# Four attentions in one kernel: another order of products in a turn, centred weights, a later division

### What is the reference?

```python
# attentions of layers 0, 1 and 3: 12 heads of 16 columns; layer 1 normalises q and k per head,
# layer 3 adds a second, "quantum" attention with one head
attn = softmax(q @ k.T * 16 ** -0.5)
h = layernorm(h + (attn @ v) @ w_proj)

# feed-forward of layer 1: 12 heads of 64 columns
qkv = x @ qkv_w + qkv_b
q, k = layernorm(q, q_norm_w, q_norm_b), layernorm(k, k_norm_w, k_norm_b)   # over the 64 columns
o = softmax(q * 64 ** -0.5 @ k.T) @ v
h = layernorm(h + (masked_gates[..., None] * o) @ proj_w + proj_b)

# attention of layer 2: q and k orthonormalised (QR), squared dot products mixed over heads
mixed = conv_w @ concat(attn_g, attn_g) + conv_b
h = layernorm(h + (softmax(mixed) @ v) @ proj_w.T + proj_b)
```

### Which lines change?

In `attention`, TensorE's turn projects the values of the next tile and the output of the previous one after the probabilities' product, and VectorE adds the previous output after the division. In the second attention, VectorE takes the mean over each 64-column group off the weights of queries and keys of the third attention, one eighth of the columns in each turn; ScalarE and GpSimd split them then. The third attention is written out without a hardware loop; the tokens' high and low parts are made once, in the stage before; squares and scaling read PSUM, the turned heads have two buffers. The fourth attention has two buffers for exponents and products and divides one tile later. In its core:

```diff
                         for c in range(2):
                             pool.wait_ge(s["wh"], c + 1)
-                            pool.tensor_tensor(w_qkvl[:, c], w_qkv[:, c], w_qkvh[:, c], ALU.subtract).then_inc(s["wl"], 1)
+                            pool.tensor_tensor(w_qkvl[:, c, VALUES:], w_qkv[:, c, VALUES:], w_qkvh[:, c, VALUES:],
+                                               ALU.subtract).then_inc(s["wl"], 1)
                             pool.wait_ge(s["wl"], c + 1)
...
+                @block.gpsimd
+                def _(pool):
+                    if head_norm:
+                        for i in range(TILES):
+                            cols = slice(i * SLICE, (i + 1) * SLICE)
+                            pool.wait_ge(s["wh"], 3 + i)
+                            pool.tensor_tensor(w_qkvl[:, :, cols], w_qkv[:, :, cols], w_qkvh[:, :, cols],
+                                               ALU.subtract).then_inc(s["wl"], 1)
+                        pool.wait_ge(s["wl"], 2 + TILES)
+
                 @block.tensor
...
-                        if ahead > 0:
-                            project_values(i + 1)
                         if ahead > 1:
                             project_heads(i + 2)
-                        if not first:
-                            project_output(i - 1)
                         at_least(pe, s["pt"], i + 1)
                         at_least(pe, s["vcopy"], i + 1)
                         for h in range(H):
@@ -605,6 +614,10 @@
                                 last = pe.matmul(PS[r, QVB, 0:D], QFT[r, :], X[r, i, :], start=True, stop=True,
                                                  skip_group_check=True)
                             last.then_inc(s["qv"], 1)
+                        if ahead > 0:
+                            project_values(i + 1)
+                        if not first:
+                            project_output(i - 1)
...
                             values_out(i + 1)
+                        if head_norm:
+                            cols = slice(i * SLICE, (i + 1) * SLICE)
+                            act.wait_ge(s["wcent"], i + 1)
+                            act.activation(w_qkvh[:, :, cols], w_qkv[:, :, cols], ACT.Copy).then_inc(s["wh"], 1)
 
...
                             dve.tensor_tensor(xi, o, xi, ALU.add).then_inc(s["added"], 1)
+
+                    def centre_weights(i):
+
+                        st = Steps(dve, s["wsum"], 2, i)
+                        part = w_qkv[:, :, i * SLICE:(i + 1) * SLICE].rearrange("p c (h d) -> p c h d", d=WD)
+                        st.link(dve.tensor_reduce(wmean[:], part, AX.X, ALU.add))
+                        st.link(dve.tensor_scalar(wmean[:], wmean[:], 1.0 / WD, None, ALU.mult))
+                        dve.tensor_tensor(part, part, spread(wmean[:], WD), ALU.subtract).then_inc(s["wcent"], 1)
...
-                            add_output(i - 1)
+                        if head_norm:
+                            centre_weights(i)
                         dve.wait_ge(s["pv"], i + 1)
                         at_least(dve, s["yt"], i)
                         dve.tensor_tensor(Y[:].rearrange("p (h d) -> p h d", d=HD),
                                           PS[:, YB, 0:D].rearrange("p (h d) -> p h d", d=HD),
                                           spread(rinv[:], HD), ALU.mult).then_inc(s["yn"], 1)
+                        if not first:
+                            add_output(i - 1)
                         if quantum:
+                            at_least(dve, s["added"], i)
                             dve.wait_ge(s["qv"], i + 1)
...
-                        own(pool, done, i * 2 + 2)
-
-                    def stage(i):
-                        stage_parts(i, xq, k["qk"], k["xts"])
-                        stage_parts(i, xv, k["v"], k["xtv"])
-
-                    stage(0)
-                    with pool.Fori(1, TILES) as i:
-                        stage(i)
-
                 @block.tensor
                 def _(pe):
                     landed(pe, "w_proj", "w_projb")
 
...
+                        ts = slice(i * P, (i + 1) * P)
+                        terms = [(c, u, v) for c in range(2) for u, v in ((XH, w_qkvh), (x_low, w_qkvh), (XH, w_qkvl))]
                         for m, (c, u, v) in enumerate(terms):
-                            last = pe.matmul(PS[:, bank, 0:HB], u[:, c, :], v[:, c, block * HB:(block + 1) * HB],
+                            last = pe.matmul(PS[:, bank, 0:HB], u[0:KB, c, ts], v[:, c, block * HB:(block + 1) * HB],
                                              start=(m == 0), stop=(m == len(terms) - 1))
                         return last
 
                     def project(i):
-                        own(pe, k["xts"], i * 2 + 2)
-                        own(pe, k["cent"], i)
-                        for b in range(4):
-                            last = product(b, xq, b)
-                        last.then_inc(k["qk"], 1)
+                        if i < TILES:
+                            at_least(pe, k["scaled"], i)
+                            for b in range(4):
+                                last = product(b, i, b)
+                                if b % 2 == 1:
+                                    last.then_inc(k["qk"], 1)
 
                     def project_values(i):
-                        own(pe, k["xtv"], i * 2 + 2)
-                        own(pe, k["expin"], i)
-                        own(pe, k["added"], i - 1)
-                        for b in range(2):
-                            last = product(6 + b, xv, 4 + b)
...
-                    def turn(i, first, last_turn):
-                        if not last_turn:
-                            project(i + 1)
...
+                    project(0)
+                    project_values(0)
+                    project(1)
+                    for i in range(TILES):
...
-                        if not first:
+                        if i > 0:
                             turn_output(i - 1)
                             project_output(i - 1)
-                        own(pe, k["pt"], i + 1)
+                        pe.wait_ge(k["pt"], i + 1)
...
-                        if not last_turn:
-                            project_values(i + 1)
...
+                        project_values(i + 1)
+                        project(i + 2)
+                    turn_output(TILES - 1)
+                    pe.wait_ge(k["added"], TILES - 1)
+                    project_output(TILES - 1)
...
                     def square(i):
-                        act.wait_ge(k["cent"], i + 1)
-                        act.activation(SW[:], CW[:].rearrange("p h d -> p (h d)"), ACT.Square).then_inc(k["sq"], 1)
+                        if i < TILES:
+                            for j in range(2):
+                                act.wait_ge(k["qk"], 2 * i + j + 1)
+                                at_least(act, k["var"], 2 * i + j - 1)
+                                act.activation(SW[:, j * 2 * HB:(j + 1) * 2 * HB].rearrange("p (b n) -> p b n", b=2),
+                                               PS[:, 2 * j:2 * j + 2, 0:HB], ACT.Square).then_inc(k["sq"], 1)
...
+                    for i in range(TILES):
                         act.wait_ge(k["expin"], i + 1)
                         act.activation(S[:], S[:], ACT.Exp, scale=WD ** -0.5).then_inc(k["expd"], 1)
...
+                        if i > 0:
+                            output_out(i - 1)
+                        values_out(i + 1)
+                        affine(i + 1)
+                        square(i + 2)
+                    output_out(TILES - 1)
...
-                    def take(i):
-                        st = Steps(dve, k["take"], 2, i)
-                        dve.wait_ge(k["qk"], i + 1)
-                        qk = PS[:, 0:4, 0:HB].rearrange("p b (h d) -> p b h d", d=WD)
-                        cw = CW[:].rearrange("p (b h) d -> p b h d", b=4)
-                        mean = wm[:].rearrange("p (b h) -> p b h", b=4)
-                        st.link(dve.tensor_reduce(mean, qk, AX.X, ALU.add))
-                        st.link(dve.tensor_scalar(wm[:], wm[:], 1.0 / WD, None, ALU.mult))
-                        dve.tensor_tensor(cw, qk, spread(mean, WD), ALU.subtract).then_inc(k["cent"], 1)
-                        st.end()
-
-                    def prepare(i, adding=False):
-                        st = Steps(dve, k["prep"], 3 + ROOT_STEPS, i)
-                        dve.wait_ge(k["sq"], i + 1)
-                        st.link(dve.tensor_reduce(wv[:], SW[:].rearrange("p (h d) -> p h d", d=WD), AX.X, ALU.add))
-                        if adding:
-                            add_output(i - 2)
-                        st.link(dve.tensor_scalar(wv[:], wv[:], 1.0 / WD, LN_EPS, ALU.mult, ALU.add))
-                        rsqrt(dve, st, wr[:], wv[:], wt[:])
-                        st.link(dve.tensor_tensor(QKW[:].rearrange("p (h d) n -> p h (d n)", d=2), CW[:], spread(wr[:], WD), ALU.mult))
```

(203 more changed lines are left out.)

45 lines of the change are left out of this document (21 added, 24 removed).

### What did one profiled run look like?

One profiled execution on the slowest core, in us unless ns is written; L12 is line 12 of the kernel. 1 busy time (PEld: TensorE's weight loads), 2 busy tenths in 40 slices (PEclk: granted clock), 3 DMA queues, 4 the chain that ended last, 5 costly groups with the idle time before them and its releaser, 6 DMA issues. The chain is left out here.

```text
span 1421.9 us, 28938 instructions
## 1 busy us (share of the span) xinstructions
PE 904.6 (64%) x11939; PEld 768.9 (54%) x11939; DVE 830.3 (58%) x1870; ACT 365.2 (26%) x619; POOL 127.8 (9%) x79
## 2 busy tenths in 40 slices
PE   6984529648776600000007649999999599479995
PEld 6663417547776400000006538988989366468885
DVE  1446585466776269989963524445443455645655
ACT  0115312112332210000002117565553121034331
POOL 1001020010110000000000011122110000021210
PEclk9566665566998855555555559999999555589998
DMA  5300020000000120000010202111100000110000
GB/s 166 73 3 1 0 60 4 2 0 3 0 0 1 45 44 0 0 0 0 0 44 2 79 0 79 39 39 39 39 0 0 2 3 3 68 67 34 34 0 23
DMA packets 18108, 35.44 MB, mean 25 GB/s; under 512 B 7054, under 2 KB 13463, under 8 KB 17818
## 3 DMA queue, kind: packets, MB, share of 16 engines
q1 hardware_dynamic: 14588, 31.36, 7.1%
q10 hardware_dynamic: 3424, 2.71, 0.6%
HBM read 30.92 MB, written 3.15 MB: 24 GB/s over the span
## 5 line engine op out<-in xcount | busy, mean ns | idle before, releaser
L1209 PE MATMUL PS<-w_lasting,qr_tok 128*96 128x128 f32 x16 | 5.1, 420 | 247.7 <-POOL DT L1197 247.7
L1209 PEld LDWEIGHTS PS<-w_lasting,qr_tok 128*96 128x96 f32 x16 | 3.1, 199 | 248.7 <-issue 247.9
L1688 DVE TENSOR_TENSOR moe_hl<-moe_hf,moe_hh 128x512 fp32r<-128x512 f32 x96 | 91.6, 965 | 73.3 <-ACT moe_hh L1671 73.3
L1645 PE MATMUL PS<-moe_wl,moe_hh 128*128 128x192 f32 x384 | 105.6, 275 | 0.0
L1645 PE MATMUL PS<-moe_wh,moe_hl 128*128 128x192 f32 x384 | 105.5, 275 | 0.0
L1645 PE MATMUL PS<-moe_wh,moe_hh 128*128 128x192 f32 x384 | 105.3, 274 | 0.0
L1671 ACT ACTIVATE moe_hf<-PS,w_lasting 128x512 f32<-128x512 f32 x96 | 67.4, 702 | 54.1 <-PE PS L1564 34.5
L1645 PEld LDWEIGHTS PS<-moe_wh,moe_hh 128*128 128x128 f32 x384 | 74.1, 193 | 0.6
L1645 PEld LDWEIGHTS PS<-moe_wl,moe_hh 128*128 128x128 f32 x384 | 74.1, 193 | 0.6
L1645 PEld LDWEIGHTS PS<-moe_wh,moe_hl 128*128 128x128 f32 x384 | 74.1, 193 | 0.0
L1671 ACT ACTIVATE moe_hh<-PS,w_lasting 128x512 fp32r<-128x512 f32 x96 | 67.4, 702 | 0.0
(11 more groups left out here) (345 smaller groups left out, 2516.3 us busy)
## 6 DMA issues: line engine op xcount, KB each, us to landing
raw<-in_moe_w SPq DMA_DIRECT2D x8, 768.0 KB, 4.4
raw<-in_moe_w SPq DMA_DIRECT2D x8, 576.0 KB, 5.3
raw<-in_gu SPq DMA_DIRECT2D x6, 768.0 KB, 4.4
raw<-in_down SPq DMA_DIRECT2D x6, 384.0 KB, 4.9
w_w_qkv<-in_w_qkv SPq DMA_DIRECT2D x1, 1728.0 KB
patches<-in_patches ACTq DMA_DIRECT2D x2, 768.0 KB, 9.4
patches<-in_patches SPq DMA_DIRECT2D x2, 768.0 KB, 13.3
heads_there<-qr_tok SPq DMA_DIRECT2D x4, 384.0 KB, 2.4
```

What stands on the lines that cost most here:

```text
L1209: last = pe.transpose(PS[0:KC, DB, c * P:(c + 1) * P], D2[:, i, c * KC:(c + 1) * KC], ident[:])
L1645: last = pe.matmul(PS[:, 4 + 2 * half + t // 2, (t % 2) * D:(t % 2 + 1) * D], h[:, half, f, t * P:(t + 1) * P], w[:, f, :], start=(m == 0) ...
L1688: dve.tensor_tensor(hL[:, half, f, :], hF[:, f % 2, :], hH[:, half, f, :], ALU.subtract).then_inc(k["low"], 1)
```

### How fast was the old version?

| | before |
|---|---|
| median of three runs | 1416.71 us |
| profiled execution | 1423.7 us |
| span of its core | 1421.9 us |
| mean granted TensorE clock | 0.724 |
| PE busy | 904.6 us (64%) |
| PEld busy | 768.9 us (54%) |
| DVE busy | 830.3 us (58%) |
| ACT busy | 365.2 us (26%) |
| POOL busy | 127.8 us (9%) |

### Did it help?

The kernel now needs 0.65% more time.

The changed kernel takes 1425.11 us against 1416.86 us (18 runs of each, side by side): ratio 1.0065, 95% interval 1.0044 to 1.0086, so slower by about 9 us where 28 us less were forecast. The profiled execution spans 1427.9 us, at a mean granted clock of 0.714, a share of full speed (0.724 before).

What follows compares the result with a forecast made beforehand. The prediction took VectorE's work to bound the third attention, a serial chain the fourth, and busy TensorE the 16-column ones. Its terms summed as 1416.7 - 18 - 8 - 2 = 1388.7 us, say 1389 us, range 1362 to 1405.

Steps and rivals of the forecast that it cites:

- it can only change the clock. I put 2 us on it: 16-column attentions: TensorE is already busy 19.38 of 20 us, so reordering its products removes hardly any wait; 2 us gained.
- The case that the prediction named against itself: 16-column attentions: split dense products keep the clock at 0.50, about 15 us each, kernel 1434 us; over 1% slower: 0.05.
- 8 x 1.7 = 14 us, and some 4 us more: Third attention: turns fall from 17.91 to 16.2 us, and the start loses staging and first centring; 18 us gained in sum.
- the loop through VectorE, ScalarE and TensorE: Third attention: affine step and scores, no longer hidden behind centring, leave about half of VectorE's 3.7 us a turn.
- 17.91 us: Third attention before the change: one turn's length, from one affine step of ScalarE to the next.
- 8 x 0.95 = 8 us: Fourth attention: TensorE's waits of 0.48 us for the divided output and 0.47 us for its copy go; 8 us gained.
- 1.3 us were estimated: Second attention: centring the weights costs VectorE some 1.3 us a turn, behind TensorE.

### Why was the prediction wrong?

**Main cause: TensorE's new order of products in the 16-column attentions keeps it at its lower clock.** The prediction gave this order 2 us of gain, and the price of a lower clock to a case with little chance. With the whole order undone, and all else of the change kept, the kernel took 0.9933 of the time before, with it 1.0065: 1.3%, some 19 us. With the order undone the first attention's stage took 100.4 us instead of 114.2, the last one's 104.4 us instead of 115.6. In the new order TensorE is busy 53.93 of 55 us in the first attention's turns, so its clock sets the turn; in the old one it was busy 47.60 us and made more products. With values, heads and output projected in a row, the granted clock was 0.75 over most of the first attention's turns (0.62 in the profiled execution of before); with small products put between them it was 0.50, the lower level of 1.2 GHz, in every kernel measured that has the new order. The first attention's span from first to last turned probabilities was 51 to 58 us in the four kernels with the old order of products and 61 to 63 us in the four with the new; the last attention's 55 to 67 us and 68 to 69 us. The profiled executions are no exceptions: over the whole kernel the granted clock was 0.711 to 0.722 in all 42 executions of the kernels with the new order, and 0.724 to 0.743 in the 62 with the old one whose clock is on record.

TensorE's order alone put back made it 0.9988, 0.8% or 11 us of the 19; the rest came when VectorE's addition was put back too, and whether that share is real the intervals leave open. What in the order the clock answers to is not shown either: the second attention ran at 0.50 with both orders.

So the step that failed is "it can only change the clock. I put 2 us on it". The clock had been read off one stretch of 20 us in the last attention, where it was 0.50 and nothing was left to lose; in the same trace the first attention's turns ran at 0.62. The case that the prediction named against itself, dense products split into shorter stretches at 0.50, some 15 us in each of three attentions, is what the runs showed in two of the three: 13.8 and 11.3 us, and 0.7 us in the second. Of some 37 us between forecast and result this step makes 21 us, the third attention some 16 and the fourth some 7, and the second attention gave 8.5 us back (estimates from the medians and the stages).

**Step "8 x 1.7 = 14 us, and some 4 us more" (third attention): a cost was left out.** Written out in the kernel before with nothing else changed, this stage grew from 202.4 to 218.6 us and the kernel by 1.0% (1.0039 to 1.0164), 14 us. The changed stage is written out too, and took 200.65 us: 18 us less than the written-out one, the size that was forecast, and about what the writing-out costs. That the whole price stands in the changed kernel is not shown, for no run has the new order in a loop. Its gaps with no releaser do: 9.0 us over seven turns, up to 1.92 us at a time, against 2.0 us before. The lower clock of the written-out kernel (0.77 over the stage, 0.84 before) does not: it is 0.83. By their timing these gaps are late instructions: all 57 such gaps over 1 us in the eight traces end 1.2 to 1.6 us after the end of a packet of the instruction queue. No run changed the fetching alone. The Trainium skill ("Runtime: NRT & Kernel Launch", section "Instruction fetch mechanics") says that straight code is streamed at a mostly hidden cost and that kernels prefer full unrolling; here the loop was faster by 14 us, and the measurement decides.

The prediction let the loop through VectorE, ScalarE and TensorE take half of VectorE's gain, and did not add up TensorE's own turn; the loop took all of it. VectorE lost 3.7 us a turn and waited for TensorE instead: over seven turns its two main waits went from 15.1 to 53.6 us, and the turn stayed at 19.1 us (the prediction's 17.91 us held for every other turn before; those between took 19.7 to 21.9 us). TensorE's products fill 15.1 us of it; in the rest it stands, 9.0 us over the seven turns for no releaser and 7.7 us for ScalarE's copy of the turned output.

**Step "8 x 0.95 = 8 us" (fourth attention): the waits went, the run-out was forgotten.** Its eight turns got 6.3 us shorter, the later division leaves two tiles to finish, 3.9 us, and the start grew by 1.3 us: 1.2 us by the timelines. With this loop undone the kernel took 1.0081 of the time before instead of 1.0065, within both intervals.

**Not foreseen, on the other side:** the second attention's stage got 8.5 us shorter (111.0 to 102.5 us), because its front splits a third of the weights where it split all (last section). It took 101.6 to 104.4 us in all six kernels with that front, and 109.9 and 111.0 us in the two without it. That and the small gains above are what is left when the order is undone: 9 us.

**The centred weights** cost VectorE 1.24 us a turn in the second attention, where 1.3 us were estimated, and the turns little, as expected: the eight span 51.3 us against 49.3 us, and 48.4 us where the order was undone and the centring kept.

### What carries over to other kernels?

Where TensorE has hardly a gap, the order of its products is still not neutral, for the clock can go with it: look at the granted clock stage by stage, over whole stages, and measure a new order alone before it is put together with other changes. Work taken off one engine is worth what the next one in the loop leaves of it; add up TensorE's turn as well. Writing out a loop of hundreds of small products is a change of its own, with a price to be measured by itself.

### What did the runs show of the hardware?

A VectorE operation of 0.18 us on 24 columns took 3.94 and 4.04 us while GpSimd subtracted 2304 columns in the second attention's front. VectorE and GpSimd there, before:

```profile
175.95 10.21 POOL L461 TENSOR_TENSOR w_qkvl<-w_w_qkv,w_qkvh 97x2304 fp32r<-97x2304 f32 x2 [53.09 <-ACT w_qkvh L455]
177.13 3.94 DVE L471 TENSOR_SCALAR hma<-hma 128x24 f32<-128x24 f32 x1
181.11 0.56 DVE L472 TENSOR_TENSOR CNA<-PS,hma 128x384 f32<-128x384 f32 x1
181.59 0.55 DVE L470 TENSOR_REDUCE hma<-PS 128x24 f32<-128x384 f32 x1
182.17 4.04 DVE L471 TENSOR_SCALAR hma<-hma 128x24 f32<-128x24 f32 x1
```

After, with 768 columns:

```profile
183.08 3.72 POOL L463 TENSOR_TENSOR w_qkvl<-w_w_qkv,w_qkvh 97x768 fp32r<-97x768 f32 x2 [51.42 <-ACT w_qkvh L457]
183.52 1.41 DVE L474 TENSOR_SCALAR hma<-hma 128x24 f32<-128x24 f32 x1
186.02 0.80 DVE L474 TENSOR_SCALAR hma<-hma 128x24 f32<-128x24 f32 x1
```

The two operations lost 7.6 us before and 1.9 us after, 5.8 us of the stage's 8.5 us. The Trainium skill ("SBUF — State Buffer", section "SBUF: two separate sides") says that VectorE and GpSimd share a pair of ports under an exclusive lock, which GpSimd's operation, or a VectorE operation of certain kinds (in a two-port mode, or with two inputs in SBUF), holds for its whole instruction. The trace agrees, with VectorE's two small operations ending as GpSimd's two (5.1 us each) do; that they are of those kinds no row shows. VectorE's operations on PSUM at 181.11 and 181.59 us ran beside GpSimd's second and kept their 0.56 us.
